# Sparse graph attention: one table of x, K and V, and one gather for a node's own row

### What does this kernel compute?

```python
# x: (4096, 256), adj: (4096, 4096) of 0/1 with density 0.000488, 8 heads of 64
adj = maximum(adj, eye(n))
keys    = einsum('nj,hjk->hnk', x, Wks)
queries = einsum('nj,hjk->hnk', x, Wqs)
values  = einsum('nj,hjk->hnk', x, Wvs)
atts = einsum('hqk,hmk->hqm', queries, keys) / 8 - 1e16 * (1 - adj)
y = einsum('hqm,hmk,hko->qo', softmax(atts), values, Wo)
out = layernorm(x + y)      # over the last axis, no scale or shift
```

### Which lines change?

One table in DRAM holds x, K and V of each node (5 KB). GpSimd copies x into it with 8 DMAs from DRAM to DRAM during the early stage. A node no longer stands in its own adjacency list: the diagonal is cleared, and the own row is gathered first, whole with x, into one place. The other slots are gathered with an index that counts 1 KB pieces of the table, so that a gather starts at K. The first 4 tiles still gather x by itself. The residual is no longer a product of the identity with gathered x: TensorE turns the kept transpose of x back into PSUM. SBUF is laid out anew: gathered rows have one pool of 159 KB, 143 of it before tile 12, shared with the adjacency buffers, and the late adjacency tiles use buffers 6 and 7 in place of 0 and 1.

```diff
-    BUFFER = [t % BUFFERS if t < FIRST_LATE else t % 2 for t in range(T)]
+    BUFFER = [t % BUFFERS if t < FIRST_LATE else BUFFERS - 2 + t % 2 for t in range(T)]
...
+    PIECE = 6
+    UNITS = 159
+    SLOT_UNITS = 2 * HK // D
+    FIRST_UNIT = PIECE * HK // D
+    EARLY_UNITS = UNITS - 2 * N // D
...
+        pieces = kvx.rearrange("n (a d) -> (n a) d", d=D)
...
 GpSimd:
+            for c in range(X_COPIES):
+                pool.wait_ge(xT_ps, 3 * c + 1)
+                part = slice(c * N // X_COPIES, (c + 1) * N // X_COPIES)
+                nc.gpsimd.dma_start(x_rows[part, :], x[part, :]).then_inc(x_copied, 16)
             write_order(0)
             read_order(0)
...
-            def fetch_x(t):
...
-            def fetch(t):
-
-                place = ORDER[t]
-                pool.wait_ge(adj_used, SCANNED[t])
-                if ROOM[t][1]:
-                    pool.wait_ge(pv_ps, ROOM[t][1])
-                for a in range(CAP[t]):
...
+            def fetch_self(t):
+
+                own_kv = bass.IndirectOffsetOnAxis(ap=rec[:, ORDER[t], 0:1], axis=0)
+                own = bass.IndirectOffsetOnAxis(ap=near[:, ORDER[t], 0:1], axis=0)
+                pool.wait_ge(near_ok, 2 * (t // GT) + 2)
+                pool.wait_ge(adj_used, SCANNED[t])
+                if max(ROOM[t][1], t - RING + 1) > 0:
+                    pool.wait_ge(pv_ps, max(ROOM[t][1], t - RING + 1))
+                if t < X_FIRST:
+                    nc.gpsimd.indirect_dma_start(gathered(t)[:, 0, :], None, pieces, own_kv).then_inc(self_in[t % RING], 16)
+                else:
+                    nc.gpsimd.indirect_dma_start(with_x(t), None, kvx[:, :], own).then_inc(self_in[t % RING], 16)
+
+            def fetch_others(t):
+
+                for a in range(1, CAP[t]):
+                    nc.gpsimd.indirect_dma_start(gathered(t)[:, a, :], None, pieces,
+                                                 bass.IndirectOffsetOnAxis(ap=rec[:, ORDER[t], a:a + 1], axis=0),
+                                                 bounds_check=N * WIDE // D - 1, oob_is_err=False).then_inc(kv_in[t % RING], 16)
...
 TensorE, project_sum:
-                nc.tensor.matmul(banks[Y_PS][:, 0:D], ident[:], xq(t), start=True, stop=False)
+                for c in range(DC):
+                    nc.tensor.matmul(banks[Y_PS][:, c * P:(c + 1) * P], xT[:, t % SIDES, c, :], ident[:],
+                                     start=(c == 0), stop=False, is_transpose=True)
...
             for v in range(T + 1):
+                if v + 1 < T:
+                    query(v + 1)
                 if v:
                     accumulate(v - 1)
                 if late_tile(v) is not None:
                     pack(late_tile(v))
-                if v + 2 < T:
-                    query(v + 2)
-                if v + 3 < T:
-                    turned(v + 3)
                 if v:
                     project_sum(v - 1)
+                if v + 2 < T:
+                    turned(v + 2)
...
 VectorE:
-            def itself(t):
+            def without_self(t):
+
+                dve.wait_ge(others_ok, 1)
                 dve.wait_ge(adj_in[BUFFER[t]], USES[t] * PARTS * 16)
                 d = adj_buffer(t)[:, t * P:(t + 1) * P]
-                nc.vector.tensor_tensor(d, d, ident[:], ALU.max).then_inc(diag_ok, 1)
+                nc.vector.tensor_tensor(d, d, others[:], ALU.mult).then_inc(diag_ok, 1)
...
             def scan(t):
 
                 if t + 1 < T:
-                    itself(t + 1)
+                    without_self(t + 1)
                 largest(t)
...
+                nc.vector.tensor_scalar(rec[:, ts, :], near[:, ts, :], float(WIDE // D), 1.0, ALU.mult, ALU.add).then_inc(near_ok, 1)
```

More of the change, by code:

```diff
@@ L44, in graph_attention_resnorm_kernel @@
     LIMITS = [(0, 1, 12), (1, 3, 5), (3, 6, 4), (6, 10, 3), (10, 15, 2), (15, 16, 1)]
+    WIDE = 2 * HK + D
     ORDER = [15, 12, 7, 13, 3, 10, 2, 9, 11, 0, 14, 5, 4, 8, 1, 6] + [GT + i for i in (2, 11, 12, 8, 4, 3, 10, 13, 1, 0, 5, 6, 14, 9, 7, 15)]
@@ L52, in graph_attention_resnorm_kernel, with scanned_from @@
     BUFFERS = 8
+    BUFFER = [t % BUFFERS if t < FIRST_LATE else BUFFERS - 2 + t % 2 for t in range(T)]
     PARTS = 4
-    BUFFER = [t % BUFFERS if t < FIRST_LATE else t % 2 for t in range(T)]
     USES = [BUFFER[:t + 1].count(BUFFER[t]) for t in range(T)]
     LAST_USE = [max([e for e in range(t) if BUFFER[e] == BUFFER[t]], default=-1) for t in range(T)]
-    SLOTS = 25
-    MORE = 8
+    PIECE = 6
+    UNITS = 159
+    POOL = UNITS * D
+    SLOT_UNITS = 2 * HK // D
+    FIRST_UNIT = PIECE * HK // D
+    ADJ_0 = POOL - BUFFERS * N
+    EARLY_UNITS = UNITS - 2 * N // D
     MORE_FROM = 12
-    PER = N // (2 * HK)
+    X_FIRST = 4
+    X_COPIES = 8
     def rooms():
-        user = [-1] * (SLOTS + MORE)
+        user = [-1] * UNITS
         plan = []
         for t, c in enumerate(CAP):
[L69 to L72, removed]
+            size = 1 + c * SLOT_UNITS
+            n = UNITS if t >= MORE_FROM else EARLY_UNITS
+            a = min(range(FIRST_UNIT, n - size + 1), key=lambda a: (max(user[a:a + size]), a))
+            plan.append((a, max(user[a:a + size]) + 1))
+            user[a:a + size] = [t] * size
         return plan
     ROOM = rooms()
[L77 to L83, removed]
+    assert all(ROOM[t][1] <= max(t - 2, 0) for t in range(T))
+    def scanned_from(a, b):
+        return max([t for t in range(T) if a * D < ADJ_0 + (BUFFER[t] + 1) * N and b * D > ADJ_0 + BUFFER[t] * N], default=-1) + 1
+    SCANNED = [scanned_from(ROOM[t][0], ROOM[t][0] + 1 + CAP[t] * SLOT_UNITS) for t in range(T)]
     WEIGHED = 3
@@ L93, in graph_attention_resnorm_kernel @@
     RESULTS = 5
-    X_AHEAD = 2
     LAG = 7
@@ L99, in graph_attention_resnorm_kernel @@
     LISTS_AT = 12
-    HALF = N // 2
-    kv = nc.dram_tensor("kv_table", (N, 2 * HK), fp32, kind="Internal").ap()
+    kvx = nc.dram_tensor("kvx_table", (N, WIDE), fp32, kind="Internal").ap()
     order = nc.dram_tensor("order_table", (N, 1 + NEAR), i32, kind="Internal").ap()
@@ L115, in graph_attention_resnorm_kernel @@
         ident = sb("ident", [P, P])
+        others = sb("others", [P, P])
         digit = sb("digit", [P, DIGITS, P], bf16)
@@ L124, in graph_attention_resnorm_kernel @@
         nodes = sb("nodes", [P, T], i32)
-        w = sb("w", [P, DC, 3 * HK])
+        w = sb("w", [P, DC, HK])
         wo_sb = sb("wo_sb", [P, HC, D])
         eps = sb("eps", [P, 1])
[L129 to L132, removed]
+        space = sb("space", [P, POOL])
+        xT = sb("xT", [P, SIDES, DC, P])
         keys = sb("keys", [P, BATCH, SEGS * 8], i32)
@@ L151, in graph_attention_resnorm_kernel @@
         near = sb("near", [P, T, 1 + NEAR], i32)
-        mask = sb("mask", [P, T, NEAR])
+        mask = sb("mask", [P, T, 1 + NEAR])
         crowd = sb("crowd", [P, 2 * len(BATCHES)])
@@ L156, in graph_attention_resnorm_kernel @@
         flag = sb("flag", [P, 1], i32)
-        spent = row[:].rearrange("p b c -> p (b c)")
-        prod = spent[:, 0:PIECE * HK].rearrange("p (a c) -> p a c", c=HK)
-        later_x = spent[:, (SIDES - 1) * 2 * HK:].rearrange("p (u d) -> p u d", d=D)
+        prod = space[:, 0:PIECE * HK].rearrange("p (a c) -> p a c", c=HK)
+        row = space[:, 0:SIDES * 2 * HK].rearrange("p (b c) -> p b c", c=2 * HK)
+        row_x = space[:, SIDES * 2 * HK:SIDES * WIDE].rearrange("p (b d) -> p b d", d=D)
+        w_kv = space[:, SIDES * WIDE:SIDES * WIDE + DC * 2 * HK].rearrange("p (c k) -> p c k", c=DC)
+        assert SIDES * WIDE + DC * 2 * HK <= ADJ_0
         lg = sb("lg", [P, SIDES, CAPS[0], H])
@@ L174, in graph_attention_resnorm_kernel @@
         shift = sb("shift", [P, SIDES, 1])
[L176 to L179, removed]
+        logits = space[:, POOL - 2 * N:POOL - N]
+        kT = space[0:KD, POOL - N:POOL]
+        spare = space[:, 0:POOL - 2 * N]
         taken = [0]
@@ L214, in graph_attention_resnorm_kernel @@
         wk_in = sem("wk_in")
+        x_copied = sem("x_copied")
+        x_first = [sem(f"x_first{i}") for i in range(X_FIRST)]
         wv_in = sem("wv_in")
@@ L227, in graph_attention_resnorm_kernel @@
         ident_ok = sem("ident_ok")
+        others_ok = sem("others_ok")
         before_zero = sem("before_zero")
@@ L278, in graph_attention_resnorm_kernel @@
         kv_in = [sem(f"kv_in{i}") for i in range(RING)]
-        xq_in = [sem(f"xq_in{i}") for i in range(RING)]
+        self_in = [sem(f"self_in{i}") for i in range(RING)]
         given = [sem(f"given{i}") for i in range(RESULTS)]
@@ L322, in graph_attention_resnorm_kernel, with with_x @@
         adj_v = adj.rearrange("(t p) (h m) -> t h p m", p=P, h=2)
-        kv_v = kv.rearrange("(t p) c -> t p c", p=P)
+        x_rows = kvx[:, 0:D]
+        kv_rows = kvx[:, D:WIDE]
+        pieces = kvx.rearrange("n (a d) -> (n a) d", d=D)
+        kv_v = kv_rows.rearrange("(t p) c -> t p c", p=P)
         order_g = order.rearrange("(g i p) c -> g p i c", i=GT, p=P)
```

(97 more changed lines are left out.)

### What does the profiler show before the change?

The page is one execution under the profiler, slowest core; times in us unless marked ns, Lnnn a source line. Parts: engine busy times, 40 slices in busy tenths (PEclk is TensorE's granted clock), DMA queues, the critical chain, the costliest instruction groups (busy, mean ns, idle before and its releaser), DMA issues. The chain is left out here.

```text
span 515.5 us, 5410 instructions
## 1 busy us (share of the span) xinstructions
PE 403.9 (78%) x1568; PEld 233.0 (45%) x1582; DVE 317.4 (62%) x801; ACT 164.6 (32%) x481; POOL 237.3 (46%) x226
## 2 busy tenths in 40 slices
PE   5989999969989998787699229488697792299970
PEld 2334443323334443364457117366475571177660
DVE  1116043251521436777998999698986974999930
ACT  2222222211223320033235103435355361223680
POOL 2000000000056025775068778788787777787320
PEclk9989999988989999799799759979899898679996
DMA  9999999999999999999996503897678784767010
GB/s 294 402 413 403 404 413 410 350 364 409 407 409 355 370 394 412 404 407 407 405 348 216 176 7 96 268 308 229 215 239 273 238 301 168 240 187 251 27 40 14
DMA packets 55119, 150.46 MB, mean 292 GB/s; under 512 B 14942, under 2 KB 20062, under 8 KB 55088
## 3 DMA queue, kind: packets, MB, share of 16 engines
q1 hardware_dynamic: 25376, 69.35, 35.2%
q0 software_dynamic: 20640, 59.90, 34.3%
q10 hardware_dynamic: 9072, 20.84, 10.4%
HBM read 137.64 MB, written 21.25 MB: 308 GB/s over the span
## 5 line engine op out<-in xcount | busy, mean ns | idle before, releaser
L469 POOL DMA_INDIRECT arena<-kv_table,near x114 | 126.2, 1107 | 61.2 <-issue 33.2
L545 PE MATMUL bank<-w,xT 128*128 128x512 f32 x256 | 118.5, 607 | 1.5 <-DMA w<-in_L_gnn_Wks_dram 1.5
L598 PE MATMUL bank<-ident,arena 128*128 128x128 f32 x456 | 65.6, 303 | 59.3 <-DVE arena L1042 59.1
L433 POOL DMA_INDIRECT order_table<-rec,rank x32 | 33.0, 1031 | 150.2 <-DVE rank L948 140.8
L598 PEld LDWEIGHTS bank<-ident,arena 128*128 128x128 f32 x456 | 59.2, 158 | 66.8 <-issue 62.4
L996 DVE TENSOR_TENSOR row<-arena,bank 128x1024 f32<-128x1024 f32 (+5 forms) x34 | 65.8, 1936 | 20.3 <-DMA arena<-kv_table,near 14.7
L521 PE MATMUL bank<-arena,digit 128*128 128x512 bf16 x242 | 65.6, 410 | 12.0 <-DVE arena L861 11.3
L861 DVE TENSOR_TENSOR arena<-arena,ident 128x128 f32<-128x128 f32 x32 | 9.3, 290 | 105.2 <-DMA arena<-in_adj_dram 105.2
L583 PE MATMUL bank<-w,xT 128*128 128x512 f32 x128 | 67.2, 651 | 5.5 <-DVE lg L1027 4.5
L545 PEld LDWEIGHTS bank<-w,xT 128*128 128x128 f32 x256 | 47.9, 197 | 50.3 <-issue 49.8
L1042 DVE TENSOR_TENSOR arena<-arena,pr 128x1536 f32<-128x1536 f32 (+2 forms) x48 | 67.0, 1424 | 1.1
(11 more groups left out here) (87 smaller groups left out, 338.7 us busy)
## 6 DMA issues: line engine op xcount, KB each, us to landing
arena<-in_adj_dram SPq DMA_DIRECT2D x128, 512.0 KB, 18.9
kv_table<-row ACTq DMA_DIRECT2D x32, 512.0 KB, 7.5
row_x<-in_x_dram ACTq DMA_DIRECT2D x31, 128.0 KB, 7.0
arena<-kv_table,near POOLq DMA_INDIRECT x114, 5.5
w<-in_L_gnn_Wks_dram SPq DMA_DIRECT2D x2, 256.0 KB, 4.1
w<-in_L_gnn_Wvs_dram SPq DMA_DIRECT2D x2, 256.0 KB, 5.0
w<-in_L_gnn_Wqs_dram SPq DMA_DIRECT2D x2, 256.0 KB, 17.7
wo_sb<-in_L_gnn_Wo_dram SPq DMA_DIRECT2D x1, 512.0 KB, 7.4
```

Source lines behind the costliest of these rows:

```text
L433: nc.gpsimd.indirect_dma_start(order[:, :], bass.IndirectOffsetOnAxis(ap=rank[:, i:i + 1], axis=0), rec[:, i, :], None).then_inc(order_out ...
L469: nc.gpsimd.indirect_dma_start(gathered(t)[:, a, :], None, kv[:, :], bass.IndirectOffsetOnAxis(ap=near[:, place, 1 + a:2 + a], axis=0), bo ...
L545: last = nc.tensor.matmul(banks[KV + 2 * (n % 2) + j][:], xT[:, n % 2, c, :], w[:, c, j * HK:(j + 1) * HK], start=(c == 0), stop=(c == DC ...
L598: last = nc.tensor.matmul(banks[OT_PS[t % 2]][:, k * P:(k + 1) * P], v[:, a, HK + k * P:HK + (k + 1) * P], ident[:], start=(a == 0 and k = ...
```

### What were the times without the change?

| | |
|---|---|
| median of 3 runs | 516.01 us (515.53 to 519.65) |
| profiled execution | 517.27 us, its span 515.5 us |
| TensorE matmul / VectorE / GpSimd / ScalarE busy | 403.9 / 317.4 / 237.3 / 164.6 us |
| mean DMA rate | 292 GB/s, 150.46 MB |
| gathers of K and V rows, GpSimd | 114, 126.2 us busy |
| scatters of results, GpSimd | 32, 37.8 us busy |
| VectorE idle ahead of the diagonal of an adjacency tile, released mostly by that tile's DMA | 105.2 us |

### What was expected?

It took the DMA as the limit up to about 200 us, then VectorE with GpSimd close behind. 516 - 13 (fewer gathers) + 6 (copy of x) + 3 (wait for tile 24) = 512 us, range 499 to 526.

### Did it help?

Slower: a run takes 3.5% more time than it did.

The changed kernel takes 535.34 us (median of 4 runs, 532.39 to 541.98) against 516.01 before: ratio 1.0347, 95% interval 1.0266 to 1.0428, so slower by about 3.5%. The ratio is taken over all fast runs of both kernels and leaves out the 541.98 us, a run in a slower state, so it is not the quotient of the two medians. The prediction was 512 us with 499 to 526. The profiled execution took 538.08 us, its span 536.3 us; before, the span was 515.5, so 20.8 us are to be found.

A forecast was written before the change was run, and what follows sets the result against it.

The forecast's parts named there:

- The copy of x into the table: Early stage, where the DMA is full: 4.2 MB at 383 GB/s is 11 us, of which 6 us were taken as delay.
- The slack that the forecast granted to tiles 20 to 23: Early stage: adjacency tiles 20 to 23 have some slack, so only 6 of the copy's 11 us count as delay.
- Adjacency tile 24 behind tile 22's buffer: Before the first score: VectorE must wait for tile 24, which lay there already before; put at 3 us.
- A late gain of 13 us from 28 fewer gathers: Mostly late stage: 28 of 32 x gathers go, about 38 us of GpSimd, counted as 13 us of gain.
- VectorE sets the pace: Late stage: VectorE limits, GpSimd close behind; from 300 to 340 us they work 34.31 and 31.77 of 40 us.
- GpSimd's 38 us: GpSimd time of the 28 removed gathers, mostly late; only VectorE's 14.7 us of waits for gathered rows come from late gathers.
- A wider pool that lets gathers start sooner: Pool of gathered rows: gathers can start sooner, named beside the 13 us of gain without a size of its own.
- The transposes in place of the product with the identity: TensorE: the transposes that restore x cost about what the old product did.
- The way to slower that the forecast named: Copy delays the early stage 12 us, wait for tile 24 costs 8, only 8 won late: 528 us; slower by over 1% 0.28.
- 1 KB packets: Early stage: in the slower case, the copy's packets of this size delay the whole stage by 12 us.

### Why was the prediction wrong?

The forecast was 512 us: 516, less 13 us of late gain from 28 fewer gathers, plus 6 us for the copy of x and 3 us for a wait for adjacency tile 24. It measured 535.34 us. The main cause of the slower kernel is that the change makes VectorE wait in four places: for adjacency tiles that load later because of the copy, for tile 24 behind the buffer of tile 22, for queries, and for gathered rows. The first two delay its first score (its first product of queries and keys, which opens the late stage) by 17.6 of the 20.8 us by which the span grew; the other two eat the gain of the late stage: from the score of tile 9 to that of tile 31 the changed kernel took 198.0 us (198.4 before), and 180.7 with all four undone. Against the forecast, 16.2 us were missed in the late stage (13 us of gain that did not come, and 3.2 us of loss) and 8.6 us ahead of it (17.6 in place of 9).

- **The copy of x into the table, taken as 6 us of delay: it was 7.5 to 9.3.** The copy needed 10.4 us of all 16 DMA engines in a stretch where they were already full, and adjacency tiles 20 to 23 were scanned 9.3 to 9.7 us later. With the copy left out (such a kernel has no x from the fifth tile on, and serves as a price only) tile 20 came 7.5 us sooner. The slack that the forecast granted to tiles 20 to 23 came too late. VectorE had waited for the DMA at 16 of the first 19 tiles before the change, and TensorE, which takes its work in order, waited behind it (16.0 us up to 200 us, 9.4 before the change), and at tile 16 the lag already stood at 8.4 us. The mechanism was right and the size was off. VectorE's diagonal of tile 16, before and after the change (start us, duration, instruction, idle time before it and what ended it):

```profile
134.42 0.29 DVE L861 TENSOR_TENSOR arena<-arena,ident 128x128 f32<-128x128 f32 x1 [6.70 <-DMA arena<-in_adj_dram]
142.82 0.29 DVE L879 TENSOR_TENSOR space<-space,others 128x128 f32<-128x128 f32 x1 [6.25 <-DMA space<-in_adj_dram]
```

- **Adjacency tile 24 behind tile 22's buffer, taken as 3 us: it was 8 to 9.** VectorE waited 11.93 us for tile 24, against 3.39 before; so it did not lie there already in the kernel before, as the forecast had it. With only the old rotation of buffers restored the wait was 2.36 us and the first score came 8.6 us sooner. Before, 104 of the 128 loads that bring the adjacency tiles, four to a tile, had been issued by 200 us, tiles 24 and 25 among them; in the changed kernel it was 96, and the load of tile 24 was issued at 204.4 us, when VectorE was about to stand in front of it. With the copy left out and the old rotation restored the first score stood at 209.0 us (207.8 before the change), and the kernel took 521.18 us, ratio 1.0052.
- **A late gain of 13 us from 28 fewer gathers: there was none, and this step failed.** That VectorE sets the pace, and that GpSimd's 38 us count only as far as VectorE waits, was right: with 24 gathers of x left out of the old kernel, and nothing else, it took 500.86 us (ratio 0.9665), 17 to 18 us less, and VectorE's idle time ahead of scores fell from 20.0 to 2.4 us (that for rows from 14.7 to 0.9). The forecast looked only at what left the queue and not at how the rest was reordered:
  - The query of a tile moved behind the projection of another and the turning of x, and VectorE waited 12.1 us for queries (1.4 before). With both early delays undone and TensorE's old order restored, the kernel took 511.29 us, about 10 us less than without the old order.
  - The own row of the next tile was issued ahead of the other rows of the present one. At the tile with 12 neighbour slots GpSimd stood 15.8 us for a place in SBUF, with four rows of the tile before behind it, which needed no place any more; VectorE then waited 4.1 and 4.8 us for rows. With that tile's place freed earlier by a change of addresses alone, on top of the rest, the kernel took 501.77 us, ratio 0.9678. The Trainium skill ("PSUM — Partial Sum Buffer", Engine vs sequencer instructions) says that GpSimd's queue is strictly first in, first out; the trace agrees, with the 15.8 us for which those four rows stood behind.
- **A wider pool that lets gathers start sooner: not for the tile that mattered.** More SBUF did not help at the 12-slot tile, whose place was freed when tile 20 was summed in the new plan and tile 19 in the old. Whether it helped elsewhere was not tried.
- **The transposes in place of the product with the identity: right.** Two transposes (L621) take 0.38 us a tile, the old product (L607) took 0.60:

```profile
480.96 0.60 PE L607 MATMUL bank<-row_x,ident 128*128 128x256 f32 x2
484.93 0.38 PE L621 MATMUL bank<-ident,xT 128*128 128x128 f32 x2
```

The sum with measured sizes: 17.6 us up to the first score and 3.2 us after it make the 20.8 us between the spans. The 3.2 us lie ahead of the score of tile 9, where VectorE waited 12.5 us for adjacency tiles in place of 7.1; what lengthened these waits stays open. The way to slower that the forecast named, the copy and the wait for tile 24 together, was the right pair, and the second of its early sizes (12 and 8 us) was near the measured 8.6, the first above the 9.3; but it still granted 8 us of late gain.

### What carries over to other kernels?

When an issue is taken off a queue, read the new order of every queue that the change touches: each instruction that moved ahead of others brings its waits with it, and whatever stands behind it waits too, even if it needs nothing. Bytes added where the DMA is full are paid nearly at their full time (here 7.5 to 9.3 of 10.4 us), unless the trace shows the engine behind them with work in hand all along, and not at the last tiles alone. And where a late buffer is chosen, the last user of that buffer decides when its load may start: a buffer last used eight tiles back, in place of two, was worth 8.6 us here.

### What did the runs show of the hardware?

A DRAM-to-DRAM copy of 1 KB rows, written 5 KB apart, took 10.4 us of 16 engines for 4.16 MB, 400 GB/s, the pace at which the loads beside it went (388 GB/s in all from 100 to 200 us), so the second DRAM side did not make it dearer here. The forecast spoke of 1 KB packets; the trace does not show them. Up to 120 us the copies are all that GpSimd's queue moves (packets, MB, share of 16 engines), and they go at about 3.7 KB a packet:

```profile
q0 software_dynamic: 956, 3.52, 7.3%
```

GpSimd's time for a gather of 128 rows did not follow its bytes: the 5 KB rows had a mean of 1118 ns, the 4 KB rows 1088, and 1 KB rows of x 998 (four issues; 1025 and 1117 in the kernel before), each with a gap of 0.3 us before the next. So fewer issues, and not smaller ones, relieved GpSimd here.
